# Second pair of keys formed in slot 5 and taken in slots 6 and 7, with the key norm and key sum steps one to three slots later

**Profile.** The page is one execution under the profiler, slowest core; times in us unless marked ns, Lnnn a source line. Parts: engine busy times, 40 slices in busy tenths (PEclk is TensorE's granted clock), DMA queues, the critical chain, the costliest instruction groups (busy, mean ns, idle before and its releaser), DMA issues. The chain is left out here.

```text
span 20220.1 us, 192448 instructions
## 1 busy us (share of the span) xinstructions
PE 16360.2 (81%) x48256; PEld 5408.6 (27%) x48256; DVE 16085.7 (80%) x14598; ACT 10072.0 (50%) x15215; POOL 11954.9 (59%) x5892
## 2 busy tenths in 40 slices
PE   8788878888788887888788887888878888677766
PEld 5222222222222222222222222222222222111112
DVE  0688878888788887888788887888878888888864
ACT  1455545555455554555455554555545554555531
POOL 0566656666566665666566665666656665666630
PEclk8777777777777777777777777777777777666665
DMA  3222222222222222322222222222222222222235
GB/s 116 97 103 103 103 91 103 103 103 104 91 103 105 104 105 91 106 106 105 92 103 103 103 103 91 103 103 103 103 91 103 103 103 88 80 80 80 79 119 199
DMA packets 802567, 2060.18 MB, mean 102 GB/s; under 512 B 123837, under 2 KB 124835, under 8 KB 784852
## 3 DMA queue, kind: packets, MB, share of 16 engines
q1 hardware_dynamic: 793108, 1990.35, 28.4%
q10 hardware_dynamic: 9216, 67.11, 0.8%
HBM read 1636.69 MB, written 420.55 MB: 102 GB/s over the span
## 5 line engine op out<-in xcount | busy, mean ns | idle before, releaser
L1100 POOL TENSOR_TENSOR weighted<-h_mem,c_sb 128x1024 f32<-128x1024 f32 x4096 | 8920.8, 2184 | 3195.2 <-DVE h_mem L980 3195.2
L980 DVE TENSOR_TENSOR_SCAN h_mem<-decay_mem,h_mem,banks 128x512 f32<-128x512 f32 x8192 | 10044.4, 1268 | 305.1 <-ACT decay_mem L747 156.9
L510 PE MATMUL banks<-weighted,pick 128*64 128x512 f32 x16384 | 5929.9, 822 | 1743.0 <-POOL weighted L1100 1716.4
L747 ACT ACTIVATE decay_mem<-spread_mem,A 128x512 f32<-128x512 f32 x8192 | 5343.2, 713 | 2581.2 <-DVE h_mem L980 2489.1
L972 DVE TENSOR_TENSOR banks<-spread_mem,banks 128x1024 f32<-128x1024 f32 x4096 | 5028.1, 1228 | 579.1 <-DMA spread_mem<-u_scr 472.5
L1112 POOL TENSOR_TENSOR sp_c<-sp_c,sp_e 128x1024 f32<-128x1024 f32 x256 | 604.4, 2361 | 3697.1 <-ACT sp_c L731 3697.1
L510 PEld LDWEIGHTS banks<-weighted,pick 128*64 128x64 f32 x16384 | 1394.2, 176 | 4768.2 <-issue 2503.7
L418 PE MATMUL banks<-windows_mem,w_taps 128*32 128x512 f32 (+3 forms) x12288 | 2315.9, 577 | 0.0
L898 DVE TENSOR_TENSOR keys<-banks,bk_b 128x32 f32<-128x32 f32 x512 | 96.5, 188 | 2360.8 <-ACT x_t L668 2360.8
L754 ACT ACTIVATE c_sb<-banks 128x512 f32<-128x512 f32 x1024 | 603.5, 589 | 2519.3 <-PE banks L499 2360.7
L499 PE MATMUL banks<-dbl,onehot 32*128 32x512 f32 x2048 | 1618.8, 880 | 12.1 <-ACT dt L720 12.1
(11 more groups left out here) (117 smaller groups left out, 13015.9 us busy)
## 6 DMA issues: line engine op xcount, KB each, us to landing
spread_mem<-dt_scr SPq DMA_DIRECT2D x1024, 512.0 KB, 4.7
spread_mem<-u_scr SPq DMA_DIRECT2D x1024, 512.0 KB, 6.3
windows_mem<-in_x SPq DMA_DIRECT2D x256, 1792.0 KB, 9.9
dt_scr<-dt SPq DMA_DIRECT2D x256, 512.0 KB, 2.7
u_scr<-u SPq DMA_DIRECT2D x256, 512.0 KB, 5.2
xr_scr<-xr SPq DMA_DIRECT2D x256, 256.0 KB, 2.0
spread_mem<-xr_scr SPq DMA_DIRECT2D x64, 1024.0 KB
out<-h_mem ACTq DMA_DIRECT2D x64, 1024.0 KB, 9.4
```

Of the source, the lines that this page charges most:

```text
L510: last = nc.tensor.matmul(y_ps[h][64 * k:64 * k + 64, :], pick[:, i, :], weighted[:, (2 * m + k) % WRING, i, :], start=g == 0 and i == 0, ...
L747: last = nc.scalar.activation(decay[:, n % DRING, i, :], dt4[:, p, i, :], ACT.Exp, scale=A[:, g, 2 * p + i:2 * p + i + 1])
L980: nc.vector.tensor_tensor_scan(states(par, n)[:, i, :], decay[:, n % DRING, i, :], unit_ps[:, i, :], states(1 - par, n)[:, i, CH - 1:CH], ...
L1100: nc.gpsimd.tensor_tensor(weighted[:, n % WRING, :, :], states(par, n), c_sb[:, g % 2, None, :].broadcast_to([128, 2, CH]), ALU.mult).then ...
```

**Timings so far.**

| what | value |
|---|---|
| median of three runs | 20222.86 us (20221.9 to 20225.01) |
| the profiled execution's own time | 20221.96 us |
| its span in the trace | 20220.1 us |
| busy time of TensorE (PE) | 16360.2 us, 81% |
| busy time of VectorE (DVE) | 16085.7 us, 80% |
| busy time of GpSimd (POOL) | 11954.9 us, 59% |
| busy time of ScalarE (ACT) | 10072.0 us, 50% |
| idle time of VectorE before `take_keys` (L898), released by `take_xt` (L668) | 2360.8 us in 281 waits |

**Computes.**

```python
# layer 0
K = (einsum('oi,bihw->bohw', wk, x) + bk).reshape(B, -1, N)      # 16 features a position
Kn = K / norm(K, axis=1)
mat = einsum('bmn,bcn->bmc', Kn, V)
msum = vsum + einsum('bnm,bmc->bcn', Qn, mat)
# layer 1
dA = exp(dt[..., None] * A)[0]
dBx = (dt[..., None] * Bm[:, :, None, :] * xm[..., None])[0]
def step(h, inp):
    dA_t, dBx_t, C_t = inp
    h = dA_t * h + dBx_t
    return (h, h @ C_t)
y = ys[None] + Dp * xm
y = (y * silu(z)) @ out_proj_w.T
```

**Modification.** TensorE forms the second pair of a chunk's keys in slot 5 instead of slot 4. ScalarE takes the transposed copy in slot 6 instead of slot 4, and VectorE takes the keys in slot 7 instead of slot 5. GpSimd squares the keys in slot 9 instead of 6, VectorE reduces the squares in slot 9 instead of 7, ScalarE forms the norm in slot 10 instead of 8, GpSimd normalizes in slot 11 instead of 10, TensorE forms the key sums in slot 13 instead of 12 and VectorE adds them in slot 14 instead of 13, and TensorE forms the queries in slot 15 instead of 14. No instruction is added or removed.

```diff
--- before.py
+++ after.py
@@ -546,8 +546,8 @@
                             if prev:
                                 pe.wait_ge(s["xr_ready"], after(q - 2))
                             features(f, 1 - par, (f - (1 - par)) * 8 + 16)
-                        if layer0 and n in (0, 4):
-                            keys_and_xt(c, (c - par) * 8 + 16, par, n // 4)
+                        if layer0 and n in (0, 5):
+                            keys_and_xt(c, (c - par) * 8 + 16, par, n // 5)
                         if n == 1 and ahead:
                             pe.wait_ge(s["g_copied"], after(f))
                             project_x(f, 1 - par, 0)
@@ -585,9 +585,9 @@
                                 elif ahead:
                                     pe.wait_ge(s["sp_lin"], after(f * 2 + 1))
                             convolve(c, par, *TAPS_AT[n])
-                        if layer0 and n == 12:
+                        if layer0 and n == 13:
                             key_sums(c)
-                        if layer0 and n == 14:
+                        if layer0 and n == 15:
                             queries(c)
 
             def section(img, layer0):
@@ -771,8 +771,8 @@
                             decays(f, n + 3 - S)
                         if n == 0 and ahead:
                             features(f, 1 - par)
-                        if layer0 and n in (0, 4):
-                            take_xt(c, n // 4)
+                        if layer0 and n in (0, 6):
+                            take_xt(c, n // 6)
                         if n % 4 == 0:
                             g = n // 4 + 1
                             if g < GROUPS:
@@ -798,7 +798,7 @@
                             softplus_positive(f)
                         if n == 6 and prev:
                             take_out(q - 1)
-                        if layer0 and n == 8:
+                        if layer0 and n == 10:
                             key_norms(c)
                         if layer0 and n == 12:
                             norm_relu(c)
@@ -1007,11 +1007,11 @@
                         if n == 7 and prev:
                             channel_stats(q - 1)
                         if layer0:
-                            if n in (1, 5):
-                                take_keys(c, n // 4)
-                            if n == 7:
+                            if n in (1, 7):
+                                take_keys(c, n // 6)
+                            if n == 9:
                                 reduce_keys(c)
-                            if n == 13:
+                            if n == 14:
                                 add_sums(c)
                     if layer0:
                         take_queries(c, w * BODY + j, img * 32 + 48)
@@ -1143,9 +1143,9 @@
                             weigh(q - 1, S - 1, 1 - par)
                         if n == 2 and prev:
                             gate(q - 1)
-                        if layer0 and n == 6:
+                        if layer0 and n == 9:
                             key_squares(c)
-                        if layer0 and n == 10:
+                        if layer0 and n == 11:
                             normalize_keys(c)
                         if ahead:
                             if n == 4:
```

**Forecast.** VectorE was taken to set the pace. With 0.5 us won and a 3.6 us wait for the squares, slot 10 comes 3.3 us later; over 224 chunks 735 us, slightly reduced: 20945 us, range 20830 to 21040.

**Effect.** Change in run time: +3.7%.

The changed kernel takes 20963.22 us (median of four runs, 20960.59 to 20965.26) against 20222.47 us: a ratio of 1.0366, 95% interval 1.0348 to 1.0384, so 741 us more. The profiled execution took 20965.26 us, its span is 20963.3 us. In 224 chunks this is 3.31 us a chunk.

The account below looks back on a forecast made before the run.

Parts of the forecast that it names:

- The squares: GpSimd's squares, behind slot 8's product, come near 9940.0; VectorE wants them at 9936.4 and waits 3.6 us.
- The pair's own wait: Ahead of slot 8, VectorE loses its 9.84 us wait but stops for xr in slot 7: 0.5 us won per chunk.
- Neither moves: Ahead of slot 8: GpSimd's softplus start (9919.73) and ScalarE's xr copy (9927.53) keep their times.
- VectorE is without a gap behind that: Behind slot 10, VectorE runs without a gap, so slot 10's delay of 3.3 us a chunk stays.
- The rival: GpSimd has the squares when VectorE asks, leaving only 0.5 us won per chunk: about 20110 us; faster by over 0.2%: 0.06.

**Why the kernel became slower, and which steps of the prediction failed.**

The main cause is the place of the squares in GpSimd's order. They were moved from slot 6 to slot 9 there, so that the rest of the softplus work, `u` and three more products now stand ahead of them. GpSimd reaches them 19.93 us behind the start of its softplus work instead of 8.90 us (means over 210 chunks): 11.03 us later, while VectorE asks for them only two slots, 7.49 us, later than before. VectorE stands still for 3.60 us a chunk. With only the squares, their reduction, the norm and the normalizing moved, and the pair, sums and queries left where they were, the kernel took 20943.79 us against 20208.44 us, a ratio of 1.0365 (1.0348 to 1.0382): the whole loss. Asking for the squares later, with their place on GpSimd left at slot 9, was not tried.

**The squares.** The prediction counted GpSimd's instructions from the start of its softplus work to the squares and said that VectorE waits 3.6 us. The trace shows 3.60 us. In one chunk GpSimd took 19.92 us from the softplus difference (its first softplus step) to the squares, without a gap (10040.21 to 10060.13).

The Trainium skill (GPSIMD Engine Reference, section 3.1) gives a two-input elementwise add on GpSimd 1.96 times VectorE's time at 2048 elements. Here a product of 128x1024 takes 2.18 us on GpSimd, and VectorE's `mix` of the same size, on a bank of PSUM, 1.23 us: 1.8 times, so the trace agrees in kind.

**The pair's own wait.** The prediction said that VectorE would run slots 6 and 7 early and then stop at the statistics for `xr` (ScalarE's copy of the output), so that 0.5 us of the 9.84 us came free. That held: from the start of the `xr` copy to slot 8 VectorE takes 1.42 us, where it took 1.85 us, so 0.43 us less. In time even this does not show: with the squares one slot earlier than in the changed kernel and the key sums and queries put back, so that the late pair was left beside squares that came in time, the kernel took 20204.76 us, a ratio of 0.9999 (0.9989 to 1.0008). The waits were 1211.1 us for `xr` and 1166.1 us for decays, which had been 200.0 and 156.9 us, and the wait for the pair fell from 2360.8 to 258.0 us. With the pair alone put back the kernel stayed at 20946.84 us.

**"Neither moves" failed.** The prediction held that neither GpSimd's softplus start nor the copy of `xr` moves, and put the whole gain ahead of slot 8 at 0.5 us a chunk. Measured from the gate (VectorE's L989, behind slot 1), the softplus starts 23.74 us behind it instead of 24.59 us and `xr` 31.52 us instead of 32.39 us; the gain from gate to slot 8 is 1.30 us, 0.87 us more than the part that the prediction had. TensorE's projections ahead of the softplus ran at a higher granted clock: 0.77 in the first 22 us behind the gate, where it was 0.69 before (means over 210 chunks). One chunk before the change (busy time of each engine with its instructions, then the granted clock, DMA share and GB/s):

```profile
9894.98:9916.98 22.00, 17.20 (x32) 5.08 (x32) 16.11 (x16) 11.16 (x16) 8.84 (x4) 0.68 0.00 0
```

This came with the late sums and queries, not with the pair: the softplus starts 23.75 us behind the gate with the pair alone put back, and 24.82 us with sums and queries alone put back.

**"VectorE is without a gap behind that" failed.** The prediction had no loss behind slot 10. The trace shows 1.01 us: TensorE forms the queries in slot 15, and VectorE waits 0.55 us for them at the chunk's end and stands idle for 0.58 us behind about every second chunk, which the profile puts down to nothing but issue; together these are 0.8 us of it. With sums and queries put back that stretch was 29.88 us, against 29.94 us before.

These two misses are one shift, seen on both sides of the gate. Both come with the late queries, and with sums and queries put back both go while the time stays: 20946.0 us. Once VectorE waits for the squares, a chunk is the way from its slot 10 to GpSimd's next softplus start, 19.9 us from there to the squares, 0.3 us for these and 0.2 us until slot 10. The first of these terms is 54.68 to 54.70 us in all four kernels with the late squares (54.53 us in the kernel before), whether the pair and the queries are early or late, and so each has a chunk of 75.09 us. That is also why the late pair changes nothing there: VectorE comes 0.3 us sooner and waits 0.3 us longer.

So the sum of the prediction, 0.5 us won and 3.8 us lost from slot 8 to 10 (3.3 us in all), had its two terms about right: 0.43 and 3.70 us, so 3.27 us, and 3.41 us a chunk with the two steps that failed. These, 0.87 us won and 1.01 us lost, nearly cancel, and the prediction had no reason for that: that the time of 20945 us came within 0.1% of 20963.22 us is in part luck. Why TensorE's projections behind the gate, which start about 1 us later with late queries (34.3 us behind slot 10 against 33.2 us), make up just that much before the softplus starts is not shown by these runs.

The rival, squares in time with only the small gain left, named what has to be mended: with the squares one slot earlier alone about 500 us came back (20457.87 us). It did not reach the kernel before, since the late queries then held VectorE longer (waits of 363.6 us in all, in place of 197.2 us) and the gain ahead of slot 8 shrank to 0.5 us. Only both edits together did.

**What to carry to other kernels.**

A small step that is moved later on a busy engine takes the place in line that it gets there, not the time of its own work: count what stands ahead of it on that engine, and where the consumer will be by then. A long wait on the pacing engine is worth only what lies between it and the next wait on the same engine; here 9.8 us brought VectorE 0.4 us, and nothing in the kernel's time, as the `xr` of the same chunk came just behind. Where single terms may hide each other, put each part back alone and compare stretches, not only times: three of these runs came within 0.1% of the changed kernel's time with other stretches. And measure a stretch from more than one mark: a mark that itself moves shows a loss on one side and a gain on the other.

**What the runs showed of the hardware.**

Moving the small matmuls of the key sums and queries by one slot changed TensorE's granted clock in the stretch behind them. In the 22 us behind the gate it was 0.69 before and 0.77 after, and 0.64 with sums and queries alone put back (means over 210 chunks), each a mix of 1.2 and 2.4 GHz. The same step shows with the pair early: 0.75 with late queries, 0.65 with early ones. With the squares one slot earlier the difference is small: 0.71 against 0.68. In the kernels with late squares the higher clock goes with shorter projections for `dt`: 685 and 678 ns a matmul with late queries, 782 and 780 ns with early ones, and ScalarE waits 0.8 us a chunk less for them (634.5 and 626.5 us in all, against 835.7 and 831.2 us). The chunk is no shorter for it, as the gate comes later by about as much. Ahead of the gate, after the change, TensorE had been working on state sums, queries and the next chunk's features and projections from 10002.61 to 10015.72, behind a wait of 2.64 us for GpSimd. Which part of that order raises the clock earlier was not tried.
